# The SiLU behind a depthwise convolution, moved from tanh and a product to one ScalarE function on pairs of blocks

### What is the reference?

```python
xb = conv_general_dilated(xb, conv_w, padding=[(3, 0)], feature_group_count=512)   # 4 taps
xb = xb + conv_b[None, :, None]
x_branch = silu(transpose(xb))                       # silu(v) = v * sigmoid(v)
x_ssm = einsum('btd,dk->btk', x_branch, x_proj_w)    # B_t, C_t, dt
dt = softplus(einsum('btk,kd->btd', dt, dt_proj_w) + dt_proj_b)
A_bar = exp(dt[..., None] * A)
Bx = dt[..., None] * B_t[:, :, None, :] * x_branch[..., None]
# h = A_bar * h + Bx ; y = sum over 16 states of h * C_t
y = y + D_param * x_branch
y = y * silu(z)
```

### Which lines change?

The last tap writes its sum to SBUF, where the SiLU's output is to stand, and ScalarE applies its own Silu there, in place, to two blocks at once (128 x 1024). The tanh and the product of the convolution go. The banks X0 and X1 come free with the last tap. The waits for readers of the old SBUF blocks stand ahead of the last tap. The SiLU is no longer doubled, so GpSimd's halvings of D and of the projection weights at the start go (the gates' biases are still halved). z keeps its tanh and product. In a half, both Silus stand at 28.5 of the schedule, one behind the other; the tanhs stood at 25.5 to 28.

```diff
+        def act_silu(h, p):
+            act.wait_ge(S.conv, conv_done(h, 2 * p + 1, TAPS - 2))
+            act.activation(xc_pair(h, p), xc_pair(h, p), ACT.Silu).then_inc(S.xc, 2)
...
# ScalarE, each half
                 act_channels(kd, X0 + kd % 2)
-                if kd % 2:
-                    for r in (kd - 1, kd):
-                        yield t + T["xc_tanh"][r]
-                        act.wait_ge(S.conv, conv_done(h, r, TAPS - 2))
-                        act.activation(xb[:, r, 0:TH], ps[:, X0 + r % 2, :], ACT.Tanh, scale=0.5).then_inc(S.xc_tanh, 1)
+            yield t + T["xc_silu"]
+            for p in range(2):
+                act_silu(h, p)
...
# VectorE, a tap
-            dve.scalar_tensor_tensor(x, xb[:, kd, tap:tap + TH], vec("conv", kd * TAPS + tap), x,
-                                     ALU.mult, ALU.add).then_inc(S.conv, 1)
-        def dve_silu(h, kd, bank):
-            dve.wait_ge(S.xc_tanh, 4 * h + kd + 1)
-            dve.scalar_tensor_tensor(xc_of(h, kd), xb[:, kd, 0:TH], 1.0, ps[:, bank, :], ALU.add, ALU.mult).then_inc(S.xc, 1)
+            dve.scalar_tensor_tensor(xc_of(h, kd) if tap == TAPS - 2 else x, xb[:, kd, tap:tap + TH],
+                                     vec("conv", kd * TAPS + tap), x, ALU.mult, ALU.add).then_inc(S.conv, 1)
...
# VectorE, each half
                     yield t + T["conv"][3 * pair + tap]
+                    if tap == TAPS - 2:
+                        dve.wait_ge(S.u, 2 * h)
                     for kd in (2 * pair, 2 * pair + 1):
+                        if tap == TAPS - 2:
+                            if kd < KD - 1:
+                                dve.wait_ge(S.dx, 4 * (h - 1) + kd + 1)
+                            elif h >= 2:
+                                dve.wait_ge(S.dx, 4 * (h - 2) + kd + 1)
                         dve_tap(h, kd, tap, X0 + kd % 2)
...
# TensorE, blocks 2 and 3 into the banks of 0 and 1
                 if kd >= 2:
-                    pe.wait_ge(S.xc, 4 * h + kd - 1)
+                    pe.wait_ge(S.conv, conv_done(h, kd - 2, TAPS - 2))
...
# the first half: ScalarE, ahead of the recurrence
-            for kd in range(KD):
-                act.wait_ge(S.conv, conv_done(0, kd, TAPS - 2))
-                act.activation(xb[:, kd, 0:TH], ps[:, FIRST_CONV[kd], :], ACT.Tanh, scale=0.5).then_inc(S.xc_tanh, 1)
+            act_table(ACT.Silu, 0)
+            for p in range(2):
+                act_silu(0, p)
...
# GpSimd, once at the start
-            pool.tensor_scalar(vecs[:, VEC["D"]:VEC["D"] + 8], vecs[:, VEC["D"]:VEC["D"] + 8], 0.5, None, ALU.mult).then_inc(S.halved, 1)
+            pool.tensor_scalar(vecs[:, VEC["bf"]:VEC["bf"] + 4], vecs[:, VEC["bf"]:VEC["bf"] + 4], 0.5, None, ALU.mult).then_inc(S.halved, 1)
...
-            pool.tensor_scalar(xpw[:], xpw[:], 0.5, None, ALU.mult).then_inc(S.halved, 1)
-            pool.wait_ge(S.halved, 2)
-            pool.tensor_scalar(xpw[:, :, 0:NS], xpw[:, :, 0:NS], 0.5, None, ALU.mult).then_inc(S.halved, 1)
-            pool.wait_ge(S.halved, 3)
```

More of the change, by code:

```diff
@@ L59 @@
         "op_ev": (12, 12.5), "hn2": (14.25, 14.25), "q_scr": 17.5, "xdT": (19.75, 19.75), "ffn_ev": (21.25, 21.25),
-        "hn3": (23.5, 23.5), "hB3": (24.5, 24.5), "xc_init": (26, 26, 28, 28), "xc_tanh": (27.25, 27.25, 28, 28),
-        "x_proj": 28.75, "first_decay": (35, 37.75), "softplus": (33.75, 34.25), "dt_copy": 37.75},
+        "hn3": (23.5, 23.5), "hB3": (24.5, 24.5), "xc_init": (26, 26, 28, 28),
+        "x_proj": 28.75, "first_decay": (35, 37.75), "softplus": (33.75, 34.25), "dt_copy": 37.75, "xc_silu": 28.5},
     "act_second": {"hn1": (-10.5, -10.5), "hB1": (6, 6), "q0": 6.25, "k0": 6.25, "q1": 7, "exp0a": 7,
@@ L64 @@
         "op_ev": (11.5, 13), "hn2": (13.75, 13.75), "q_scr": 16.5, "xdT": (19.75, 19.75), "ffn_ev": (20.75, 20.75),
-        "hn3": (24.25, 24.25), "hB3": (25, 25), "xc_init": (25.5, 25.5, 27.75, 27.75),
-        "xc_tanh": (25.5, 25.5, 27.75, 27.75), "x_proj": 29.25, "first_decay": (33.75, 41.25),
-        "softplus": (33.75, 33.75), "dt_copy": 41.25},
+        "hn3": (24.25, 24.25), "hB3": (25, 25), "xc_init": (25.5, 25.5, 27.75, 27.75), "x_proj": 29.25, "first_decay": (33.75, 41.25),
+        "softplus": (33.75, 33.75), "dt_copy": 41.25, "xc_silu": 28.5},
     "act_after": {"cp_ev": (2.75, 5), "z_tanh": (5.75, 8, 8.5, 9.25), "hA": (10.25, 10.25),
@@ L72 @@
         "ln2_moments": 13.25, "quant": 15.5, "q_steps": (16.5, 16.5, 16.5, 17.5, 17.5, 17.5), "ln3_stats": 22,
[1 row of a table removed]
+        "ln3_moments": 22.5, "pad": 25.75, "conv": (26.75, 26.75, 26.75, 28, 28, 28)},
     "dve_second": {"ln1_stats": -13.5, "ln1_moments": -11.25, "smax": (6.75, 9), "rsum": (9, 9.5),
         "ln2_stats": 13.25, "ln2_moments": 13.25, "quant": 15.5, "q_steps": (15.5, 15.5, 15.5, 16.75, 16.75, 16.75),
-        "ln3_stats": 21.5, "ln3_moments": 21.5, "pad": 24.75, "conv": (26.75, 26.75, 26.75, 28, 28, 28),
-        "xc": (27.25, 27.25, 28, 28.75)},
[1 row of a table added]
     "dve_after": {"ln4_stats": 6.25, "z": (6.5, 7.75, 8.25, 9.75), "ln4_moments": 6.5},
@@ L121 @@
              "ffn_mm", "ffn_tmp", "res1"]
-MAMBA = ["pad", "xb_mm", "xc_init", "conv", "xc_tanh", "xc", "z_mm", "z_tanh", "z_ev", "bc_mm", "bc_sb", "softplus", "spare",
+MAMBA = ["pad", "xb_mm", "xc_init", "conv", "xc", "z_mm", "z_tanh", "z_ev", "bc_mm", "bc_sb", "softplus", "spare",
          "dt_copy", "u", "dt_cut", "first_decay", "to_add"]
@@ L566, in pe_first @@
             yield PROJECT
-            pe.wait_ge(S.halved, 4)
+            pe.wait_ge(S.halved, 2)
             pe.wait_ge(S.modcol, 2)
@@ L951, in act_first @@
                 act_channels(kd, FIRST_CONV[kd])
-            for kd in range(KD):
-                act.wait_ge(S.conv, conv_done(0, kd, TAPS - 2))
-                act.activation(xb[:, kd, 0:TH], ps[:, FIRST_CONV[kd], :], ACT.Tanh, scale=0.5).then_inc(S.xc_tanh, 1)
+            act_table(ACT.Silu, 0)
+            for p in range(2):
+                act_silu(0, p)
             yield PROJECT
-            act.activation(spare_col, half_col, ACT.Softplus).then_inc(S.spare, 1)
+            act_table(ACT.Softplus, 1)
             act.wait_ge(S.dt_mm, 1)
@@ L964, in act_first, with act_table @@
                     x.then_inc(S.softplus, 1)
-            act.wait_ge(S.spare, 1)
-            act.activation(spare_col, half_col, ACT.Exp)
+            act_table(ACT.Exp, 2)
+        def act_table(func, n):
+            if n:
+                act.wait_ge(S.spare, n)
+            act.activation(spare_col, half_col, func).then_inc(S.spare, 1)
+        def act_silu(h, p):
+            act.wait_ge(S.conv, conv_done(h, 2 * p + 1, TAPS - 2))
+            act.activation(xc_pair(h, p), xc_pair(h, p), ACT.Silu).then_inc(S.xc, 2)
         def act_softplus(kd, out, row):
@@ L1408, in dve_tap, with dve_z @@
                 dve.wait_ge(S.xc_init, 4 * h + kd + 1)
-            dve.scalar_tensor_tensor(x, xb[:, kd, tap:tap + TH], vec("conv", kd * TAPS + tap), x,
-                                     ALU.mult, ALU.add).then_inc(S.conv, 1)
-        def dve_silu(h, kd, bank):
-            dve.wait_ge(S.xc_tanh, 4 * h + kd + 1)
-            dve.scalar_tensor_tensor(xc_of(h, kd), xb[:, kd, 0:TH], 1.0, ps[:, bank, :], ALU.add, ALU.mult).then_inc(S.xc, 1)
+            dve.scalar_tensor_tensor(xc_of(h, kd) if tap == TAPS - 2 else x, xb[:, kd, tap:tap + TH],
+                                     vec("conv", kd * TAPS + tap), x, ALU.mult, ALU.add).then_inc(S.conv, 1)
+        def dve_z(h, kd):
+            dve.wait_ge(S.z_tanh, 4 * h + kd + 1)
+            dve.scalar_tensor_tensor(sz[:, kd, :], sz[:, kd, :], 1.0, ps[:, Y0, :], ALU.add, ALU.mult).then_inc(S.z_ev, 1)
         def dve_first():
@@ L1493, in dve_first @@
             yield CONVOLVE
[L1494 to L1506, removed]
+            for p in (0, 2):
+                for tap in range(TAPS - 1):
+                    if p and tap == TAPS - 2:
+                        dve.wait_ge(S.ffn_out, 16)
+                    for kd in (p, p + 1):
+                        dve_tap(0, kd, tap, FIRST_CONV[kd])
             yield PROJECT
@@ L1570, in dve_before @@
                     yield t + T["conv"][3 * pair + tap]
+                    if tap == TAPS - 2:
+                        dve.wait_ge(S.u, 2 * h)
                     for kd in (2 * pair, 2 * pair + 1):
-                        dve_tap(h, kd, tap, X0 + kd % 2)
[L1573 to L1584, removed]
+                        if tap == TAPS - 2:
[3 more added lines that the diff above has]
+                                dve.wait_ge(S.dx, 4 * (h - 2) + kd + 1)
+                        dve_tap(h, kd, tap, X0 + kd % 2)
         def dve_after(g):
```

### What did one profiled run look like?

One profiled execution on the slowest core, in us unless ns is written; L12 is line 12 of the kernel. 1 busy time (PEld: TensorE's weight loads), 2 busy tenths in 40 slices (PEclk: granted clock), 3 DMA queues, 4 the chain that ended last, 5 costly groups with the idle time before them and its releaser, 6 DMA issues.

```text
span 1272.1 us, 12582 instructions
## 1 busy us (share of the span) xinstructions
PE 1146.8 (90%) x3612; PEld 639.9 (50%) x3612; DVE 1172.7 (92%) x1168; ACT 778.4 (61%) x1443; POOL 981.7 (77%) x713
## 2 busy tenths in 40 slices
PE   7989678998999899997999899997999899789896
PEld 5636333664457444764457444763457443443454
DVE  3778999999999999999999999999999999999987
ACT  2256466765776667855776667855776666645532
POOL 3216976889779897989788897989788896886852
PEclk9999989999999999999999999999999999999998
DMA  8308587766768688876868678876868686899922
GB/s 283 114 25 312 177 263 266 277 231 226 281 212 311 200 285 288 288 235 226 286 219 301 204 284 285 294 234 221 290 208 303 208 286 218 300 326 343 371 91 99
DMA packets 92309, 313.87 MB, mean 247 GB/s; under 512 B 10432, under 2 KB 15680, under 8 KB 91984
## 3 DMA queue, kind: packets, MB, share of 16 engines
q1 hardware_dynamic: 89936, 306.26, 70.0%
q10 hardware_dynamic: 2304, 6.82, 1.5%
HBM read 301.73 MB, written 11.31 MB: 246 GB/s over the span
## 4 chain that ended last, share of the span: by engine, by line
PE 43%; DVE 27%; POOL 14%; issue 9%; ACT 5%; DMA 2%; SPq 0%; DVEq 0%; POOLq 0%; ACTq 0%
PE ps L876 15%; DVE ps L1697 14%; POOL arena L1924 7%; PE ps L587 5%; DVE ps L1409 5%; PE ps L810 4%; DVE arena L1703 3%; PE ps L595 3%; PE ps L730 2%; PE ps L722 2%; PE ps L714 2%; PE ps L737 2%; PE ps L619 1%; DVE stats_before L1283 1%; DMA arena<-bc_scratch 1%
## 5 line engine op out<-in xcount | busy, mean ns | idle before, releaser
L1924 POOL TENSOR_TENSOR arena<-arena 128x1024 f32<-128x1024 f32 x255 | 600.1, 2361 | 144.8 <-PE ps L876 120.0
L1697 DVE TENSOR_TENSOR_SCAN ps<-ps,arena 128x1024 f32<-128x1024 f32 (+1 forms) x257 | 585.9, 2280 | 22.8 <-ACT ps L1248 17.0
L876 PE MATMUL ps<-arena,identF 128*128 128x512 f32 x1024 | 484.1, 603 | 48.9 <-DVE arena L1703 30.6
L1248 ACT ACTIVATE ps<-arena,negA 128x512 f32<-128x512 f32 x512 | 332.9, 683 | 86.7 <-DVE arena L1703 81.8
L876 PEld LDWEIGHTS ps<-arena,identF 128*128 128x128 f32 x1024 | 190.6, 193 | 268.7 <-issue 201.5
L1703 DVE TENSOR_TENSOR arena<-ps,arena 128x1024 f32<-128x1024 f32 x256 | 311.9, 1218 | 6.5 <-DMA arena<-bc_scratch 0.8
L891 ACT ACTIVATE arena<-arena,rnln 128x256 f32<-128x256 f32 x118 | 61.9, 589 | 38.2 <-POOL rnln L1730 25.7
L633 PE MATMUL ps<-arena,inw 128*128 128x512 f32 x128 | 62.0, 631 | 16.9 <-ACT arena L900 9.6
L1409 DVE SCALAR_TENSOR_TENSOR ps<-arena,vecs,ps 128x512 f32<-128x512 f32 x96 | 64.7, 748 | 0.9 <-ACT ps L996 0.9
L714 PE MATMUL ps<-arena,inw 128*128 128x512 f32 x128 | 60.8, 598 | 3.3 <-DVE arena L1584 3.3
L1260 ACT ACTIVATE arena<-ps 128x2 f32<-128x2 f32 x128 | 22.1, 173 | 62.9 <-DVE arena L1703 62.3
(11 more groups left out here) (223 smaller groups left out, 1700.3 us busy)
## 6 DMA issues: line engine op xcount, KB each, us to landing
arena<-bc_scratch SPq DMA_DIRECT2D x511, 512.0 KB, 5.0
arena<-in_x SPq DMA_DIRECT2D x16, 256.0 KB, 6.8
arena<-in_x SPq DMA_DIRECT2D x8, 512.0 KB, 8.1
xr_scratch<-arena SPq DMA_DIRECT2D x6, 512.0 KB, 6.8
px_scratch<-arena SPq DMA_DIRECT2D x6, 512.0 KB, 7.1
out_x<-arena SPq DMA_DIRECT2D x5, 512.0 KB, 2.6
arena<-bc_scratch SPq DMA_DIRECT2D x9, 256.0 KB, 3.6
woT<-in_woT SPq DMA_DIRECT2D x4, 512.0 KB, 9.8
```

The costliest lines, as they stand in the source:

```text
L876: x = pe.matmul(ps[:, Y, :], identF[:], inp[:, m % RING, q, :], start=False, stop=(i == BLOCK_STEPS - 1 and q == 1), skip_group_check=True)
L1248: x = act.activation(ps[:, 2 * (m % 2) + q, :], dt[:, kd, :], ACT.Exp, scale=negA[:, kd, 2 * i + q:2 * i + q + 1])
L1697: x = dve.tensor_tensor_scan(states, states, inp[:, m % RING, q, :].rearrange("p q t -> p (q t)"), 0.0, ALU.mult, ALU.add)
L1924: x = pool.tensor_tensor(inp[:, m % RING, :, :], u[:, kd:kd + 1, :].broadcast_to([P, 2, TH]), b_at[:, m % 3, :, :], ALU.mult)
```

### What were the times without the change?

| what | value |
|---|---|
| median of 3 runs | 1275.23 us (1273.31 to 1275.73) |
| profiled execution: time, and its span | 1273.65 us, 1272.1 us |
| busy: PE, DVE, ACT, POOL | 90%, 92%, 61%, 77% |
| chain that ended last: PE, DVE, POOL, issue, ACT | 43%, 27%, 14%, 9%, 5% |
| scan on DVE, L1697, x257 | 585.9 us, mean 2280 ns |
| product with C on DVE, L1703, x256 | 311.9 us, mean 1218 ns |
| taps on DVE, L1409, x96 | 64.7 us, mean 748 ns |
| y sums on PE, L876, x1024 | 484.1 us, mean 603 ns |
| decays on ACT, L1248, x512 | 332.9 us, mean 683 ns |

### Did it help?

The edit hardly moved the run time (-0.33%).

The changed kernel took 1270.81 us (median of 15 runs, 1269.07 to 1272.31), against 1275.27 us for the kernel before in the same series (15 runs, 1273.08 to 1276.91): a ratio of 0.9967, 95% interval 0.996 to 0.9975, so 4.5 us or 0.33% faster.

What follows compares the result with a forecast made beforehand. The prediction took VectorE to set the time around the change, with TensorE nearly full right behind it. It counted 0.9 us kept in each of seven halves, 6.3 us, and forecast 1269 us, range 1261 to 1277 us.

Steps and rivals of the forecast that it cites:

- VectorE sets the time at the convolution: Around the convolution, four SiLU products per half stand on VectorE's chain; removing them brings it forward about 2 us in seven halves.
- 0.9 us of it is kept per half: Of VectorE's about 2 us, 0.9 us counted as kept in each half convolved during the recurrence, 6.3 us in all.
- a wait of 0.9 us: TensorE's 3.83 us projection of the new half includes about 0.9 us waiting for the last SiLU product; ends about 1 us earlier.
- 0.4 us of slack before the query product: Layer norm's columns have about 0.4 us slack before TensorE's query product, so the return load can eat most of the gained microsecond.
- Seven equal halves: The seven halves convolved during the recurrence each keep 0.9 us: 7 x 0.9 is 6.3 us.
- The first half as about even: In the first half VectorE is done sooner, but a pair's Silu releases TensorE later than single products did; about even.
- The strongest way to the other side: Return load delays decays and attention's start beyond VectorE's gain, some 0.6 us net per half, ending at 1279.5 us; slower: 0.15.

### Why was the prediction right or wrong?

**The total.** The prediction said 1269 us, 1261 to 1277 us, and most likely faster. Measured were 1270.81 us, a ratio of 0.9967 (0.996 to 0.9975) to the kernel before. The direction was right and the size near (4.5 us gained, 6.3 us forecast). The sum behind it was not: it counted 0.9 us in each of seven halves, and the gain lies in two. Five terms of 0.9 us did not come, the second half gave about 2.7 us, and 1.0 us came with the clock; that the total came out near is in part luck.

**The main cause of the 4.5 us.** Four products of 128x512 leave VectorE in each half, where they stood on the path. That brings VectorE forward by 2.25 us in a middle half (third to seventh of the eight): its scans start 2.60 us earlier than those of the kernel before ahead of the convolution, and 4.85 us earlier behind it (their lead). In the second half 2.7 us of it lasts, and in the last half 1.0 us. Another 1.0 us came where TensorE's clock fell in the profiled execution before and not in that after, and 1.7 us was lost again in the last recurrence, 1.2 us of it next to a longer fall of the clock. That adds up to the 2.9 us which the two traces show (with rounding, and 0.1 us in the middle); the other 1.6 us of the medians' 4.5 is not located, and lies within the spread of single executions (3.8 us before, 3.2 us after). With the change in the first, the second and the last half alone, the kernel took 1270.16 us, a ratio of 0.9972 to before, within the interval the same as with the change in all halves. That run shows where the gain comes from; why it lasts in those two is read from the traces and was not tried by a run of its own.

**That VectorE sets the time at the convolution and comes forward by about 2 us** was right. With four equal products and TensorE's waits for them put back (Silu kept) the gain over a middle half's convolution was 0.00 us instead of 2.25, and the kernel took 1284.51 us, 11.0 us more than the kernel before.

**That 0.9 us of it is kept per half** was the step that failed. The steps are the 32 of a half's recurrence; the convolution of the next half falls in steps 21 to 24. In the five middle halves nothing was kept: the lead was back at 2.57 us at step 28, four steps behind the convolution. Two things meet there. TensorE is the limit behind the convolution, so only about 1.3 us of VectorE's 2.25 can arrive, which the prediction had at about 1 us. (It had read a wait of 0.9 us inside the 3.83 us of the new half's projection; without any wait the projection still took 3.62 us, so 0.2 us of it was waiting. Its end came 1.1 us earlier all the same, since it began 0.9 us earlier.) And the load that brings the table of Exp back takes 1.28 us ahead of the decays, the columns and the query product, the whole of what could arrive. The prediction named that load, read 0.4 us of slack before the query product, and then charged about nothing for it. With the load moved into idle time right behind the Silus, 1.27 us per middle half was kept up to step 28; with products and loads together, each middle half took 1.29 us more than before. The two agree: taking the products out is worth 1.3 us to a middle half, and the load costs 1.3 us.

**Seven equal halves** was the other fault in that step; the sum took one middle half for all seven. Behind the second half's convolution TensorE has no gates' or output products to do, since no half has gone before. The load made the query product 0.10 us later there, but TensorE caught up, and where it had waited 1.28 us for VectorE's product before, VectorE was now early: the attention's scores began 1.46 us earlier. Behind the last half's there is no attention for the load to delay. The schedule showed both before the change was run, and the trace of before has the wait of 1.28 us.

**The first half as about even** held. The first half's projection ended at 92.38 us instead of 91.76, and 0.5 us of that was there before the convolution began.

**The strongest way to the other side, that the load costs more than the products gave**, did not happen, but by a narrow margin: in the middle halves it was a draw.

**Where the rest of the gain would go.** What the prediction did not see is the granted clock. With the load moved off the path the kernel took 1270.56 us, and with no load around the function at all (tanh in the Silu's place) 1270.16 us, no better than the change, though each middle convolution kept 1.27 us up to step 28. In the trace with the load moved, TensorE stalled at 719 us (busy for 1.12 of 3 us) and the clock then fell from 2.4 to 1.2 GHz for part of the next 3 us (0.58 of full speed); four steps on, the lead shrank by 1.73 us. The changed kernel and the kernel before have the same stall at that place of the program (1.13 and 1.12 of 3 us) and no fall behind it, and the kernel with products put back has the stall and the fall. So neither a fuller nor an emptier TensorE explains it. Executions without a load on the path show lower mean clocks (0.974 to 0.984 in 17) than those of the changed kernel (0.980 to 0.985 in 15), and the fastest of them took 1262.93 us; why the clock falls in some and not in others stays open. The same open point holds for the 1.0 us at step 15 of the second recurrence, which may be no work of the change: the clock was at 0.74 and 0.83 at 292 to 300 us before, and at 1.00 after. In the seven profiled kernels a fall there and the missing 1.0 us go together, but not strictly with the products: the four without them at the second half's convolution had no fall, and of the two with products put back one had it (0.58 at 296 to 300 us) and one had not.

The Trainium skill says under "ScalarE: Activation LUTs", section "What ACT_TABLE_LOAD costs", that a load takes about 1283 ns and that a drain of about 1380 ns comes with it, at every switch to a different set of functions. The 1283 ns are in every trace here. The drain is not seen in this place: the decays began at 643.14 us, where the load that began at 641.84 us ended, and the price per middle half was 1.29 us.

### What carries over to other kernels?

A change that repeats n times is not worth n times one gain: look at what follows each copy, because a gain lasts only where the next thing to start was waiting for it. A function from another table costs two loads, and the one that counts is the one back: ask which activation will carry it, and whether something waits for that one. A gain on one engine arrives where another waits for it. When the granted clock falls in one kernel and not in the other, compare the stretches at the same place of the program and not at the same time: over 719 to 722 us TensorE was busy for 1.12 us with the load moved and for 1.65 us in the changed kernel, and shifted by the 0.52 us between their scans the second number is 1.13.

### What did the runs show of the hardware that was not expected?

- VectorE's product of 128x512 took 648 to 680 ns with one operand in PSUM and 654 to 2822 ns (median 1217) with both in SBUF, while GpSimd's 128x1024 products ran beside it; the kernels took 1284.51 and 1301.05 us (ratios of 1.0083 and 1.0216 to before), and differed besides in TensorE's waits for the banks, which only the faster one had. The Trainium skill says under "SBUF — State Buffer", section "Who interferes with whom", that an instruction of VectorE with two inputs in SBUF contends with a GpSimd instruction that reads SBUF, and that one with at most one, outside the modes that use both port pairs, does not. The traces agree.
- Behind one and the same stall of TensorE (1.12 or 1.13 us busy of 3 us) the granted clock fell in some kernels and stayed up in others: with the load moved off the path it fell at or near that place in five recurrences and cost 1.1 to 1.8 us each time, and in the changed kernel it fell there in none of them.
- A table load ahead of a function that waits for data anyway was free: the Silu's 1.28 us ended before the taps did.
